# Layer 0 cut into 8x8 blocks, with q products on swapped halves and its last layer norm reordered

### What is the reference?

```python
q = conv2d(conv2d(x, q_w, 0), q_dw, 1, groups=c)            # 1x1, then 3x3 per channel
kv = conv2d(conv2d(x, kv_w, 0), kv_dw, 3, groups=2 * c)     # 1x1, then 7x7 per channel
k, v = (kv[:, :c], kv[:, c:])
qp, kp = patchify(q, PATCH), patchify(k, PATCH)             # 8x8 patches
out = unpatchify(fft.ifft2(fft.fft2(qp) * fft.fft2(kp)).real)
mu = out.mean(axis=1, keepdims=True)                        # layer norm over the 32 channels
var = ((out - mu) ** 2).mean(axis=1, keepdims=True)
out = (out - mu) / sqrt(var + 1e-05) * ln_w + ln_b
out = conv2d(out * v, proj_w, 0) + proj_b
```

### Which lines change?

- The normalized image is stored as 8x8 blocks (with a margin of 3 at the left and top) and not as overlapping windows. A block column of four bands is one 128-wide weight; a window of k or v is two block rows by two block columns. Windows that begin in an odd block column are copies, on other partitions, made by DMA from SBUF to SBUF (`odd_windows`), two per piece, 20 in all. Tables for k and v have 128 rows in each of two halves.
- Matmuls that form the windows of k and v: 160 before, 90 after (a bank of four: 40 before, 20 after, and 4 smaller ones for the last block column). Those of q stay 64.
- Every patch convolution step has 8 channels and 32 patches x 2 rows (64 columns), as the four of part (1,1) had before; the other twelve had 4 channels and 128 columns. Matmuls of k and v: 320 before, 512 after. For q each channel is multiplied twice, the second time with its table's halves swapped, into the other half of the bank: 80 matmuls before, 256 after. The table of q has an extra copy of 32 columns per channel, made by ScalarE.
- The spectrum of k is then copied by two ACT operations of a step, not three, and the product is one DVE operation of a step, 128x512, not four of 64x256.
- Window jobs of the next part are put between the steps; those of (1,1) follow the first inverse transforms. The table of k is made after all windows of (0,0), not ahead of those of q.
- In the lower half all steps on even patches come first; the inverse transforms of banks 0 and 1, which are even patches, stand ahead of the last steps. x is added into banks 6 and 7 ahead of the last transposes.
- proj_b is added by GpSimd, not DVE; late weights have no buffer of their own and are loaded after the last step of k and v; x is loaded in more, smaller pieces, and the matmuls that fill the idle time ahead of group norm are 9, not 6.

```diff
+N_PIECES = GR // PATCH + 1
+MKV = [2 * PATCH * PATCH] * 2
...
+PARTS = (0, 0), (0, 1), (1, 0), (1, 1)
+NEW_PIECES = (1, 2, 0), (3, 4)
+KV, SIDE, Q = "kv", "side", "q"
...
+    kv = [(KV, i, mg) for mg in range(2) for i in NEW_PIECES[half]]
+    kv.insert(len(NEW_PIECES[half]), (SIDE, NEW_PIECES[half], None))
+    return kv + [(Q, row, wg) for wg in range(NQP // NWP) for row in range(2)] if cc == 0 else kv
...
+STEP_ORDER = [(0, cc, step) for cc in range(2) for step in range(STEPS)]
+STEP_ORDER += [(1, cc, 2 * odd + step) for odd in range(2) for cc in range(2) for step in range(2)]
...
+BETWEEN = spread(FIRST_JOB[0, 1], END_JOB[0, 1], STEPS) + spread(FIRST_JOB[1, 0], END_JOB[1, 0], STEPS)
...
+            def odd_windows(part):
+
+                for i in NEW_PIECES[part[0]]:
+                    even, odd = (kvt_flat[:, slot(i, part[1]), e] for e in range(2))
+                    sp.wait_ge(win_ev, piece_jobs(part, i))
+                    sp.dma_start(odd[0:NF], even[NF:P]).then_inc(odd_land[part], 16)
+                    sp.dma_start(odd[NF:P, 0:C * NE - BLK], even[0:NF, BLK:]).then_inc(odd_land[part], 16)
+
+            def x_rows(n):
+
+                sp.wait_ge(kv_full, n + 1)
+                sp.dma_start(flat(n), rows_in[:, BANK * n:BANK * (n + 1)]).then_inc(x_land[n], 16)
...
+                if kind == KV:
+                    if cc == 0 and group == 0:
+                        xn_ready(i)
+                    for m in range(WJ):
+                        at = P * (WJ * group + m)
+                        last = nc.tensor.matmul(bank.rearrange("p (c j g) -> p c j g", j=WJ, g=BLK)[:, :, m, :],
+                                                xn_flat[:, i, at:at + P], wkv[:, cc], start=True, stop=True)
+                elif kind == SIDE:
+                    for at, piece in enumerate(sorted(i)):
+                        last = nc.tensor.matmul(bank[:, P * at:P * (at + 1)], xn_flat[:, piece, P * NM:P * (NM + 1)], wkv[:, cc],
+                                                start=True, stop=True)
...
+            def patch_conv(n):
+
+                half, cc, step = STEP_ORDER[n]
+                part = half, cc
+                ch0, sub = step_part(cc, step)
+                odd = step // 2
+                b = 4 + n % 2 * 2
                 if n >= 2:
                     pe.wait_ge(k_ev, n - 1)
                     pe.wait_ge(v_ev, n - 1)
-                order = [(c, h) for c in range(nch) for h in range(2)]
-                split = step == 0 and nch == CG
-                if split:
-
-                    pe.wait_ge(win_ev, end - 1)
-                    order.sort(key=lambda ch: ch[1])
-                elif nch > CG:
-
-                    pe.wait_ge(win_ev, FIRST_JOB[half, cc] + len(JOBS[half, cc]) // 2 * (step // 2 + 1))
-                pieces = HALF_PIECES[0] if half == 0 else (2,) + HALF_PIECES[1]
-                for c, h in order:
-                    if split and (c, h) == (0, 1):
-                        pe.wait_ge(win_ev, end)
-                    s0, s1 = slot(pieces[h], cc), slot(pieces[h + 1], cc)
-                    for v, t in ((0, tkv), (1, tvv)):
-                        last = nc.tensor.matmul(ps[NF * v:NF * (v + 1), b, c:BANK:nch],
-                                                t[0:MKV[h], h, ch0 + c, :],
-                                                kvt[0:MKV[h], s0:s1 + 1:s1 - s0, v, ch0 - CC * cc + c, sub],
-                                                start=((c, h) == order[0] if split else h == 0),
-                                                stop=((c, h) == order[-1] if split else h == 1))
+                if odd:
+                    pe.wait_ge(odd_land[part], 32 * len(NEW_PIECES[half]))
+                    if half == 1:
+                        pe.wait_ge(odd_land[0, cc], 32 * len(NEW_PIECES[0]))
+                else:
+                    pe.wait_ge(win_ev, FIRST_JOB[part] + N_KV[part])
+                if half == 1:
+                    pe.wait_ge(win_ev, N_JOBS)
+                for c in range(NCH):
+                    for h in range(2):
+                        for v, t in ((0, tkv), (1, tvv)):
+                            last = nc.tensor.matmul(ps[NF * v:NF * (v + 1), b, c:BANK:NCH], t[:, h, ch0 + c, :],
+                                                    kvt[:, slot_pair(half, cc, h), odd, v, ch0 - CC * cc + c, 0:NEO],
+                                                    start=h == 0, stop=h == 1)
                 last.then_inc(kv_full, 1)
                 if n >= 2:
                     pe.wait_ge(spec_ready, n - 1)
-                for i in range(nch // 2):
+                pe.wait_ge(win_ev, END_JOB[half, 0])
+                for c in range(NCH):
                     for s in range(2):
-                        c = ch0 + nch // 2 * s + i
-                        last = nc.tensor.matmul(ps[NF * s:NF * (s + 1), b + 1, i:BANK // 2:nch // 2],
-                                                tqv[0:MQ, c, :], qt[0:MQ, c, :, sub], start=True, stop=True)
+                        last = nc.tensor.matmul(ps[NF * s:NF * (s + 1), b + 1, c:BANK:NCH], tqv[0:MQ, ch0 + c, NRE * s:NRE * s + NF],
+                                                qt[0:MQ, ch0 + c, :, sub], start=True, stop=True)
                 last.then_inc(q_full, 1)
...
             pe.wait_ge(tk_zero, 1)
-            keep_warm(GNB, 6)
+            keep_warm(GNB, 9)
             group_norm(0)
             make_tq()
             pe.wait_ge(data_land, 16)
-            for n in range(len(JOBS[0, 0])):
-                if n == NWG * len(HALF_PIECES[0]):
-                    make_tk()
-                window_job(0, 0, n)
+            windows(0, END_JOB[0, 0])
+            make_tk()
             pe.wait_ge(vtab_land, 32)
             pe.wait_ge(tk_ev, TK)
-            for step in range(STEPS):
-                patch_conv(0, 0, step)
-            windows(0, 1)
-            for step in range(STEPS):
-                patch_conv(0, 1, step)
-            for n in range(len(JOBS[1, 0])):
-                window_job(1, 0, n)
-                if n == 2:
-                    inverse_early()
-            for b in range(LB):
-                transposes(0, b)
-            for step in range(STEPS):
-                patch_conv(1, 0, step)
-                project(0, step)
-
-            for n in range(5):
-                window_job(1, 1, n)
-            patch_conv(1, 1, 0)
-            patch_conv(1, 1, 1)
-            for n in range(5, 8):
-                window_job(1, 1, n)
-            for b in range(2):
-                inverse_late(b)
-            patch_conv(1, 1, 2)
-            patch_conv(1, 1, 3)
+            for n in range(2 * STEPS):
+                patch_conv(n)
+                windows(*BETWEEN[n])
+            inverse_early()
+            windows(FIRST_JOB[1, 1], N_JOBS)
+            for n in range(2 * STEPS, 3 * STEPS - 1):
+                patch_conv(n)
+            for bs in ((0, 1), (2, 3)):
+                for b in bs:
+                    transposes(0, b)
+                if bs[0] == 2:
+                    inverse_late(0)
+                patch_conv(3 * STEPS - 1 + bs[0])
+                for b in bs:
+                    project(0, b)
+                if bs[0] == 2:
+                    inverse_late(1)
+                patch_conv(3 * STEPS + bs[0])
+            patch_conv(4 * STEPS - 1)
             for b in range(2):
                 add_x(b)
             for b in range(2, LB):
                 inverse_late(b)
-            for bs in ((0, 1), (2, 3)):
-                for b in bs:
-                    if b < 2:
-                        add_x(b + 2)
-                    transposes(1, b)
-                for b in bs:
-                    project(1, b)
+            pe.wait_ge(cen_ready, 2 * LB)
...
+            def product(n):
+
+                half, cc, step = STEP_ORDER[n]
+                ch0, sub = step_part(cc, step)
+                bank = ps[:, 5 + n % 2 * 2, :].rearrange("p (q n c) -> p q n c", c=NCH, q=2)
+                part = spec[:, :, sub, ch0:ch0 + NCH]
                 dve.wait_ge(q_full, n + 1)
-                for p0, there in ((0, k_first), (NF, k_ev)):
-                    dve.wait_ge(there, n + 1)
-                    for s in range(2):
-                        part = spec[p0:p0 + NF, :, sub, ch0 + nch // 2 * s:ch0 + nch // 2 * (s + 1)]
-                        last = nc.vector.tensor_tensor(part, bank[NF * s:NF * (s + 1)], part, ALU.mult)
-                last.then_inc(spec_ready, 1)
+                dve.wait_ge(k_ev, n + 1)
+                nc.vector.tensor_tensor(part, bank, part, ALU.mult).then_inc(spec_ready, 1)
...
```

More of the change, by code:

```diff
@@ L46 @@
 JP = W // PATCH
+NJB = JP + 2
 NPAT = 2 * JP * BLK
@@ L338, in slot @@
         def slot(i, cc):
[L340 to L351, removed]
@@ new lines, in slot, with slot_pair, patch_row, step_part @@
+            return SLOTS // 2 * cc + min(i, N_PIECES - 1 - i)
+        def slot_pair(half, cc, h):
```

(147 more changed lines are left out.)

416 lines of the change are left out of this document (202 added, 214 removed).

### Where does the old version spend its time?

One profiled execution on the slowest core, in us unless ns is written; L12 is line 12 of the kernel. 1 busy time (PEld: TensorE's weight loads), 2 busy tenths in 40 slices (PEclk: granted clock), 3 DMA queues, 4 the chain that ended last, 5 costly groups with the idle time before them and its releaser, 6 DMA issues.

```text
span 333.6 us, 8486 instructions; the slowest of 8 cores (332.0 to 333.6 us)
## 1 busy us (share of the span) xinstructions
PE 311.4 (93%) x3638; PEld 199.9 (60%) x3638; DVE 204.1 (61%) x400; ACT 158.1 (47%) x279; POOL 97.4 (29%) x133
## 2 busy tenths in 40 slices
PE   8399999988989999879997999999999999999996
PEld 3299998976878997366675343334533335434443
DVE  2740626057988937878510952995899699840355
ACT  1156169789666877636626003500386500485100
POOL 1250155125411414866300005000450185540000
PEclk9879999999999999989999999999999999999999
DMA  7999000004100000600342000550006400034233
GB/s 171 294 288 247 22 2 2 2 2 179 75 1 4 2 4 2 164 2 3 90 103 48 2 0 2 126 136 0 2 17 147 100 0 2 3 84 113 67 126 128
DMA packets 8391, 23.02 MB, mean 69 GB/s; under 512 B 1406, under 2 KB 2942, under 8 KB 7710
## 3 DMA queue, kind: packets, MB, share of 16 engines
q1 hardware_dynamic: 8306, 22.35, 25.1%
q0 software_dynamic: 48, 0.13, 0.1%
HBM read 11.94 MB, written 2.10 MB: 42 GB/s over the span
## 4 chain that ended last, share of the span: by engine, by line
PE 73%; DVE 9%; ACT 7%; DMA 4%; issue 2%; POOL 2%; SPq 1%; POOLq 0%
PE ps L630 38%; PE ps L509 9%; PE ps L645 6%; PE ps L550 5%; ACT arena L864 4%; DMA arena<-q_toeplitz 3%; DVE arena L1136 2%; PE ps L768 2%; PE ps L517 2%; PE ps L486 2%; PE ps L472 2%; ACT arena L869 1%; PE ps L568 1%; PE ps L619 1%; DVE small L1121 1%
## 5 line engine op out<-in xcount | busy, mean ns | idle before, releaser
L630 PE MATMUL ps<-arena,late 128*32 128x512 f32 (+3 forms) x840 | 84.2, 556 | 0.2
L630 PEld LDWEIGHTS ps<-arena,late 128*32 128x32 f32 x840 | 33.3, 108 | 49.3 <-issue 46.8
L1111 DVE TENSOR_TENSOR arena<-ps,arena 64x256 f32<-64x256 f32 x64 | 27.1, 423 | 28.2 <-ACT arena L864 27.7
L630 PE MATMUL ps<-arena,l3w 128*32 128x512 f32 (+3 forms) x432 | 41.7, 546 | 0.2 <-DVE arena L1089 0.2
L851 ACT ACTIVATE arena<-ps 112x512 f32<-112x512 f32 (+2 forms) x56 | 31.9, 594 | 18.9 <-PE ps L509 9.5
L846 ACT ACTIVATE arena<-xs,small 128x512 f32<-128x512 f32 (+2 forms) x27 | 18.1, 755 | 45.2 <-DVE small L1079 45.2
L509 PE MATMUL ps<-data,arena 128*112 128x128 f32 (+1 forms) x320 | 36.3, 274 | 0.2 <-DVE arena L1174 0.2
L509 PEld LDWEIGHTS ps<-data,arena 128*112 128x112 f32 (+1 forms) x320 | 35.2, 172 | 1.7 <-issue 1.6
L550 PE MATMUL ps<-arena,tk 112*64 112x128 f32 (+3 forms) x320 | 31.6, 253 | 2.0 <-ACT arena L869 1.9
L630 PEld LDWEIGHTS ps<-arena,l3w 128*32 128x32 f32 x432 | 19.4, 108 | 22.9 <-issue 22.3
L864 ACT ACTIVATE arena<-ps 32x512 f32<-32x512 f32 (+1 forms) x48 | 28.2, 587 | 8.3 <-PE ps L550 7.3
(11 more groups left out here) (136 smaller groups left out, 450.5 us busy)
## 6 DMA issues: line engine op xcount, KB each, us to landing
arena<-arena SPq DMA_DIRECT2D x48, 132.0 KB, 2.4
xs<-x_rows SPq DMA_DIRECT2D x1, 2048.0 KB, 8.6
arena<-arena SPq DMA_DIRECT2D x16, 119.0 KB, 2.3
arena<-k_toeplitz SPq DMA_DIRECT2D x1, 1568.0 KB, 17.2
xs<-x_bands SPq DMA_DIRECT2D x3, 512.0 KB, 7.2
out<-xs SPq DMA_DIRECT2D x3, 512.0 KB, 2.7
late<-late_weights SPq DMA_DIRECT2D x1, 1376.0 KB, 26.7
tv<-v_table SPq DMA_DIRECT2D x1, 896.0 KB
```

The lines of the kernel that those rows point to most:

```text
L630: last = nc.tensor.matmul(ps[C * r:C * (r + 1), n if bank is None else bank, W * q.start:W * q.stop], w[:, r, dx, :], buf[:, q0 + q.start: ...
L1111: last = nc.vector.tensor_tensor(part, bank[NF * s:NF * (s + 1)], part, ALU.mult)
```

### How fast was the old version?

| what | value |
|---|---|
| median of 3 runs | 335.46 us (335.16 to 335.96) |
| profiled execution | 335.39 us, span of its slowest core 333.6 us |
| PE busy | 311.4 us (93%), 3638 instructions |
| DVE busy | 204.1 us (61%), 400 instructions |
| ACT busy | 158.1 us (47%), 279 instructions |
| POOL busy | 97.4 us (29%), 133 instructions |
| mean granted TensorE clock, all cores | 0.985 |

### Did it help?

Change in run time: -1.3%.

| what | before | changed |
|---|---|---|
| median device time | 335.65 us (335.16 to 335.96, 4 runs) | 331.27 us (329.91 to 331.58, 4 runs) |
| ratio | | 0.9865, 95% interval 0.9842 to 0.9888 |
| profiled execution, span of its slowest core | 335.39 us, 333.6 us | 331.58 us, 329.8 us |
| PE busy, instructions | 311.4 us, 3638 | 308.3 us, 4240 |
| DVE / ACT busy | 204.1 / 158.1 us | 182.6 / 137.1 us |

What follows compares the result with a forecast made beforehand. TensorE sets the pace to about 50 us, then alternates with ScalarE's copies to 133 us and VectorE's layer norm from 82 to 100 us. Savings of 12 and 1.5 us sum to 13.5 us: 322 us, 8 in 10 between 313 and 330.

Steps and rivals of the forecast that it cites:

- the second multiplication of q: All 16 patch convolution steps: q goes from 0.44 or 0.47 us to about 0.95 us each, 7.8 us added.
- the narrower steps: k and v in the twelve changed steps: 2.02 us on 64 columns against about 1.9 us, 1.3 us added.
- The start: Windows of (0,0), ahead of the first step: 4.6 us saved, less 0.9 us for waiting on k's table.
- VectorE's layer norm: Upper rows, 82 to 100 us: claimed DVE busy 21.5 of 24.5 us, with the steps behind it waiting.
- The steps: Eight upper steps with the next parts' windows between them: 40 us of PE, first inverse near 82 us as before.
- k's table: In the windows of (0,0): the table is now waited for, costing 0.9 us of the 4.6 us saved.
- the 13 window jobs: Around the first inverse near 82 us: 13 more window jobs would already be done by then.
- The norm stretch: From the first inverse: PE about 36 us, DVE about 33 us, in lockstep perhaps 39 us against 51.3, 12 us saved.
- The last part: Tail of the layer: shorter copies and the earlier norm of even patches save another 1.5 us.
- The strongest way to the other side: 20 queued SBUF-to-SBUF copies, 2.4 us each: odd steps waiting for half, 24 us, would give about 346 us; slower 0.05.

### Why the forecast had the sign right and the size wrong

**The main cause.** From the first patch convolution step of layer 0 to the end of the last one TensorE hardly ever stands still, and the change took almost no TensorE time away there: it was busy for 82.0 of 86.7 us before and for 81.1 of 84.8 us after (one core near the median of each kernel). The window matmuls that went away there were paid back by the second multiplication of q and the narrower steps of k and v. Much of the rest only moved: on the median core the stretch from the first inverse transform to the last step fell by 9.7 us (51.3 to 41.6 us), and the eight steps ahead of it, which took over its window matmuls, rose by 7.6 us (35.4 to 43.0 us). The start gained 5.1 us. The layer's last part, from TensorE's last step to the scale of the next group norm, where the early norm and the shorter copies were to show, did not get shorter (20.6 to 21.0 us). Of the 6.7 us that the median core gained, the slowest of the eight kept 4.2 us. The forecast said 322 us, from 335.5 us; measured were 331.3 us, outside its range by 1.3 us.

**The step that failed.** The forecast added up TensorE's work as 40 us for the eight upper steps with their windows and about 36 us from there to the last step, 76 us in all; TensorE was busy for 81.1 us in them. The forecast's own terms speak against its lists: of the 82.0 us before, the 49 window matmuls that go after the first step take away 10.7 us, and q and the narrower steps add 7.8 and 1.3 us, which leaves 80.4 us. The 79 us that it forecast for the two stretches (40 and 39 us, from 86.7 us) would have needed the other 6.1 us out of TensorE's waits, and these were 4.7 us in all before: 3.1 us in the eight upper steps and 1.6 us behind them. It had named VectorE's layer norm, busy for 21.5 of 24.5 us, as what the steps waited for, though TensorE was busy for 22.1 of the same 24.5 us. No run puts q's single multiplication per channel back, so this account rests on the traces of the two kernels, not on an experiment.

**What makes up the difference.** Set beside the marks, the forecast's parts are 3.7 us saved at the start, 4.6 us given back in the steps (40 less 35.4 us), then 12 and 1.5 us saved: 12.6 us. Its sum of 13.5 us held only the last two. The median core gained 6.7 us: 1.4 us more than forecast at the start, 3.0 us less in the steps, 2.3 us less from the first inverse on and 1.9 us less in the last part. The device time, which goes by the slowest core, kept 4.4 us of that.

**The start, forecast 3.7 us shorter, measured 5.1 us.** The forecast had 27 window matmuls in place of 48 (4.6 us), less 0.9 us for k's table, which is now waited for. On core 1 of each kernel the windows fell from 10.48 to 6.03 us and the wait is 0.83 us: sized right, 3.6 us. The rest is luck: the first window matmul starts at 19.6 us on the median core and not at 21.4 us, which the forecast did not have. The extra warm-up matmuls are not the reason, as with six of them it starts at 19.8 us; the reason stays open. The slowest core before and after has 3.2 us (46.3 to 43.1 us).

**The steps, forecast 40 us, measured 43.0 us.** The forecast had the 13 window jobs that stood behind the first inverse move ahead of it, and TensorE, not ScalarE, set the pace there; both are so (busy for 42.2 of 43.0 us). A step costs 2.95 us, and the forecast's 2.02 and 0.95 us make 2.97 us; q's second multiplication was sized right, 0.93 us for a step. Eight steps are 23.6 us, and the windows put between them take 17.0 us at the price that the same matmuls have in a row: 40.6 us. On top come one wait of 0.8 us for ScalarE, and a term that the forecast put at nothing: a group of window matmuls between two steps costs 0.2 us more than in a row, whether it has four matmuls (1.09 against 0.89 us) or eight (1.98 against 1.79 us). Eight such groups are 1.5 us. Weight loads were busy for 40.6 of the 43.0 us, and for 30.8 of 35.4 us before: each of the added matmuls brings one.

**The norm stretch, forecast 39 us, measured 41.6 us.** The forecast had about 36 us of TensorE and about 33 us of VectorE, in lockstep 39 us. TensorE was busy for 38.9 to 39.1 us and VectorE for 27.2 us, so that TensorE's list alone filled the 39 us; the inverse transforms of the four upper banks are 3.58 us of it. The upper norm on VectorE is indeed off the path, but before the change TensorE's waits of this stretch name it for only 0.5 us. TensorE waits for ScalarE and for the late projections (0.8 and 0.6 us), and 1.2 to 1.5 us within the second of the eight lower steps, for which the profile names nothing. What this last wait is stays open.

**The last part, forecast 1.5 us shorter, measured 0.4 us longer.** This is a second step of reasoning that failed, not only a number. The forecast counted shorter copies and an earlier norm as gains, as if VectorE took up whatever is ready. It takes its calls in the order written. The centring of bank 1 and the last upper projection's add stood behind the product of the last step but one, whose copies came late: VectorE was idle for 3.0 us with 2.7 us of ready work behind it. The Trainium skill's page "PSUM — Partial Sum Buffer", section "Engine vs sequencer instructions", says that the queues of ScalarE, VectorE and GpSimd are strictly first in, first out; the trace agrees, with those 3.0 us. The test was to move only these two calls ahead of the product: the wait fell to 0.4 us, the last product came 2.6 us sooner after the one before it, and the median core took 324.25 us and not 326.80 us. At a granted clock of 1.00 in both, the first inverse to the next norm's scale took 60.4 us and not 62.4 us, so the order did it and not the clock. The device time, that of the slowest core, does not show it (ratios to the kernel before of 0.9848 with and 0.9846 without the two moves). Three other accounts fell or are small:
- The last step's copies and product ahead of bank 1's norm: 1.6 us slower, though TensorE had its last inverse 2.8 us sooner; it then waited 5.3 us for VectorE's centring.
- The norm of the even patches put back to its old place: ratio 0.9839 against 0.9865, with overlapping intervals. As placed, this part of the change bought nothing that these runs show.
- proj_b added by VectorE again: ratio 0.9808, 1.9 us less, of which 0.6 us lies between the first inverse and the next norm. Only this much can be put down to the late adds.

**The slowest core.** The forecast worked on one core and took the rest as equal, as they nearly were before (332.0 to 333.6 us, all at a mean clock of 0.985). After the change TensorE waits 2.2 us for the last product ahead of the last inverse transforms (1.2 us before), and some cores then run these at a lower granted clock and others do not: eight records took 1.94 us on four cores, where the granted clock from 128 to 136 us was 0.91 to 1.00, and 2.67, 2.86, 3.37 and 3.57 us on the others, where it was 0.63 to 0.79. Before, it was 1.00 there on all eight. Averaged over four executions, the slowest core is 1.9 us above the median of all cores, and was 0.9 us before (six executions). Part of the spread comes from the start: the first step begins between 39.5 and 43.1 us (44.8 and 46.3 us before).

**The strongest way to the other side** was that the copies from SBUF to SBUF, 2.4 us each in the forecast, would be waited for. They take longer, 5.0 and 5.4 us for 288 and 287 KB where 132 KB took 2.4 us, but TensorE's waits of layer 0 name none of them: they are hidden, as the forecast said.

**The warm-up matmuls.** Nine and six give the same time (0.9865 and 0.9864), though the clock of the first 20 us differs.

### What carries over to other kernels?

Before waits are counted as a gain, take the limiting engine's busy time off the length of the stretch: what is left is all that a better overlap can give, and here it was 1.6 of 51.3 us. Check a list of the work to come against the busy time before, less what goes and plus what comes. Work taken off an engine counts only where the engine's written order lets the next ready call run: look in the timeline for idle time just ahead of a call, and at whether the calls behind it were ready. Price a matmul in the company it will have, not from a long run of its own kind. Where a metric takes the slowest of several cores, a new idle gap on TensorE is paid by the core whose clock drops, so look at all cores, and at their median when two variants are compared.

### What did the runs show of the hardware that had not been expected?

A GpSimd add of a per-partition scalar to 128x512 float32 took 1.56 us each time; VectorE takes 0.48 us for the same:

```profile
L1526 POOL TENSOR_SCALAR xs<-xs,data x8: 1557/1562/1565, 53.0 to 113.1; 128x512 f32<-128x512 f32 x8
```

```profile
L1226 DVE TENSOR_SCALAR xs<-xs,data x8: 477/478/480, 100.1 to 102.9; 128x512 f32<-128x512 f32 x8
```

(One line of the kernel each, of the changed kernel and of the one before: shortest, median and longest in ns, first and last start in us.) The Trainium skill's "GPSIMD Engine Reference", section "4.1 Engine selection", has one-input operations on GpSimd at roughly line rate. The trace differs, with a factor of 3.3 against VectorE, and the measurement decides.

Eight window matmuls between two patch convolution steps took 1.98 us, the same in a row 1.79 us, and four took 1.09 us against 0.89 us, at the same granted clock of 1.00.
